# 24 turns of the identity ahead of x1's turn on TensorE

## The diff under test

Ahead of x1's turn, TensorE turns the identity 24 times into the eight 128x128 places of ps_T, three times over. The waits for the readers of ps_T now stand first, then the 24 turns, then the wait for x1. x1's turn then overwrites all of it.

```diff
             def x1_turn(m, i, par):
-                pe.wait_ge(s["x1_ready"], m + 1)
                 after(pe, "hhi_ready", m + 3)
                 after(pe, "hlo_ready", m + 3)
+                for c in range(C):
+                    for j in range(3 * J):
+                        pe.transpose(ps_T[:, c, j % J * P:(j % J + 1) * P], ident[:, :], ident[:, :])
+                pe.wait_ge(s["x1_ready"], m + 1)
                 for j in range(J):
                     for c in range(C):
                         last = pe.transpose(ps_T[:, c, j * P:(j + 1) * P], x1[:, j, c * P:(c + 1) * P], ident[:, :])
                 last.then_inc(s["x1T_done"], 1)
```

## What the kernel has to compute

```python
h = _layernorm(x) * (1 + ca) + sa
q, k, v = jnp.split(h @ Wqkv + bqkv, 3, axis=-1)
q = q / norm(q); k = k / norm(k)
kv = jnp.sum(k * v, axis=-2, keepdims=True)
x = x + ga * ((q * kv) @ Wout + bout)              # this is x1
h = _layernorm(x) * (1 + cb) + sb
scores = softmax(h @ router_w)
expert_weights, top_experts = jax.lax.top_k(scores, 2)
# each expert: gelu(h @ w1) @ w2, at most 1024 tokens for each choice
x = x + gb * (weighted sum of the experts + bias)
```

## The kernel as it stood

| | before |
|---|---|
| median of 3 runs | 1212.31 us |
| profiled execution, own time | 1212.11 us |
| its span | 1210.4 us |
| mean granted TensorE clock | 0.950 |
| TensorE matmul busy | 1113.9 us (92%), 7158 instructions |
| TensorE weight load busy | 1000.6 us (83%) |
| VectorE busy | 623.3 us (51%) |
| ScalarE busy | 563.1 us (47%) |
| GpSimd busy | 618.4 us (51%) |

### Its profile

One profiled execution on the slowest core, in us unless ns is written; L12 is line 12 of the kernel. 1 busy time (PEld: TensorE's weight loads), 2 busy tenths in 40 slices (PEclk: granted clock), 3 DMA queues, 4 the chain that ended last, 5 costly groups with the idle time before them and its releaser, 6 DMA issues.

```text
span 1210.4 us, 19252 instructions
## 1 busy us (share of the span) xinstructions
PE 1113.9 (92%) x7158; PEld 1000.6 (83%) x7158; DVE 623.3 (51%) x1519; ACT 563.1 (47%) x901; POOL 618.4 (51%) x661
## 2 busy tenths in 40 slices
PE   7999899989899439999999999999999999999995
PEld 5878787878788428999999999999999999999995
DVE  6677767776677424434434533543443444443332
ACT  4665566556655125444434434534433543443340
POOL 1034443344335553374574674664755755755745
PEclk9988999999889559999999999999999999999998
DMA  8997566556765442332432432332432332322312
GB/s 298 345 314 156 130 182 147 133 142 177 176 150 146 109 159 65 131 118 73 148 106 85 145 105 87 131 121 89 138 111 80 129 130 81 103 87 83 101 57 70
DMA packets 55581, 161.53 MB, mean 133 GB/s; under 512 B 11317, under 2 KB 19976, under 8 KB 53440
## 3 DMA queue, kind: packets, MB, share of 16 engines
q0 software_dynamic: 29184, 83.40, 25.1%
q1 hardware_dynamic: 26304, 76.91, 19.1%
HBM read 101.61 MB, written 67.83 MB: 140 GB/s over the span
## 4 chain that ended last, share of the span: by engine, by line
PE 62%; DMA 0%; DVE 0%; issue 0%; ACT 0%; POOL 0%; POOLq 0%
PE ps_y L1230 10%; PE ps_y L1232 10%; PE ps_y L1231 10%; PE ps_h L1216 10%; PE ps_h L1218 10%; PE ps_h L1217 10%; PE ps_x L1202 2%; DMA xin<-expert_in 0%; DVE xT_lo L1254 0%; ACT xT_hi L1159 0%; POOL out_dram L1129 0%; DVE y L1280 0%; DVE y L1287 0%; POOLq L1129 0%
## 5 line engine op out<-in xcount | busy, mean ns | idle before, releaser
L1269 DVE TENSOR_TENSOR g_lo<-g,g_hi 128x1024 fp32r<-128x1024 f32 x128 | 157.0, 1226 | 409.7 <-ACT g_hi L1178 409.7
L1174 ACT ACTIVATE g<-ps_h 128x1024 f32<-128x1024 f32 x128 | 131.5, 1027 | 413.4 <-PE ps_h L1218 413.4
L1230 PE MATMUL ps_y<-w_hi,g_hi 128*128 128x256 f32 x1024 | 291.6, 285 | 0.7 <-issue 0.7
L1232 PE MATMUL ps_y<-w_hi,g_lo 128*128 128x256 f32 x1024 | 288.5, 282 | 0.0
L1231 PE MATMUL ps_y<-w_lo,g_hi 128*128 128x256 f32 x1024 | 287.9, 281 | 0.0
L1129 POOL DMA_INDIRECT out_dram<-y,ids x128 | 136.5, 1066 | 207.5 <-DVE y L1287 173.7
L339 POOL DMA_INDIRECT expert_in<-h,row x128 | 128.1, 1001 | 196.1 <-DVE h L916 134.7
L1216 PE MATMUL ps_h<-xT_hi,w_hi 128*128 128x512 f32 x512 | 203.3, 397 | 2.5 <-DVE xT_lo L1254 2.5
L1218 PE MATMUL ps_h<-xT_hi,w_lo 128*128 128x512 f32 x512 | 203.0, 396 | 0.0
L1217 PE MATMUL ps_h<-xT_lo,w_hi 128*128 128x512 f32 x512 | 202.4, 395 | 0.0
L1230 PEld LDWEIGHTS ps_y<-w_hi,g_hi 128*128 128x128 f32 x1024 | 192.8, 188 | 4.9 <-issue 0.8
(11 more groups left out here) (174 smaller groups left out, 1748.7 us busy)
## 6 DMA issues: line engine op xcount, KB each, us to landing
expert_in<-zeros SPq DMA_DIRECT2D x16, 1040.0 KB, 16.2
xin<-expert_in SPq DMA_DIRECT2D x32, 520.0 KB, 3.7
w_raw<-in_L_ffn_w SPq DMA_DIRECT2D x16, 1024.0 KB, 5.9
xt<-in_L_attn_x SPq DMA_DIRECT2D x16, 512.0 KB, 5.4
xt<-gates_dram POOLq DMA_DIRECT2D x16, 512.0 KB, 9.7
out_dram<-x SPq DMA_DIRECT2D x16, 512.0 KB, 3.6
out_dram<-gates_dram POOLq DMA_DIRECT2D x16, 512.0 KB, 7.7
gates<-gates_dram SPq DMA_DIRECT2D x16, 384.0 KB, 6.7
```

The source lines that it names most:

```text
L1174: act.activation(g[:, q % 2], ps_h[:, q % 2], ACT.Gelu_apprx_tanh).then_inc(g_ready, 1)
L1230: pe.matmul(to, g_hi[:, par, f, rows], w2_hi[:, w, f], start=(f == 0), stop=False)
L1232: last = pe.matmul(to, g_lo[:, par, f, rows], w2_hi[:, w, f], start=False, stop=(f == FC - 1))
L1269: dve.tensor_tensor(g_lo[:, m % 2, 2 * q:2 * q + 2], g[:, q % 2], g_hi[:, m % 2, 2 * q:2 * q + 2].bitcast(F32), ALU.subtract).then_inc(glo ...
```

## On the chip

Change in run time: -1.2%.

| | before | after |
|---|---|---|
| median | 1212.74 us (4 runs, 1211.1 to 1214.13) | 1198.01 us (4 runs, 1196.43 to 1199.46) |
| profiled execution, own time | 1212.11 us | 1199.46 us |
| its span | 1210.4 us | 1197.8 us |
| mean granted TensorE clock | 0.950 | 0.970 |
| TensorE matmul busy | 1113.9 us | 1135.7 us |

The ratio of after to before is 0.9879, 95% interval [0.9861, 0.9897]: about 15 us faster. TensorE's matmul side is busy 22 us longer and the kernel is shorter.

The account below looks back on a forecast made before the run. The prediction took a loop through TensorE and VectorE as the bound, with VectorE ending TensorE's waits and a lowered clock behind them. 1212 - 20 (clock) + 7 (batches without a wait) = 1199 us, range 1183 to 1220 us.

Parts of the forecast that it names:

- The gap is free: TensorE's wait for VectorE's x1, 2.9 us in each of 12 batches: 24 identity turns of 2.8 us nearly fill it.
- pipeline's fill: In the 24 identity turns: counted once, so they take 2.8 us rather than 3.2 us.
- The clock's loss is 20 us: TensorE, 60 to 360 us: mean clock 0.91 loses 27 us of work, about 23 on the path, 20 us back.
- The four other batches pay 7 us: Batches without such a wait pay up to 2.8 us each, full gaps perhaps 0.1: 9 us at most, 7 taken.
- Turns of the identity do not keep the clock up: 1232 us: Strongest rival, in the gaps: 24 low-clock turns take 5.1 us, 13 us over half the batches; slower by over 0.3%: 0.23.
- VectorE holds the loop at its old length: near 1210 us: Milder rival: clock stays, but VectorE's chain, near full from 165 us, keeps time near 1210 us; within 0.3%: 0.12.
- the sum: Whole kernel: 1212 us less 20 us of clock won back plus 7 us for batches without a wait, 1199 us.

## Looking back

### Why the prediction was right

The main cause of the result, 1198.0 us against 1212.7, is TensorE's granted clock. Before the change TensorE ran out of work for 2.8 us in 12 of 16 batches while it waited for x1, which VectorE writes; the clock fell from 1.00 to 0.50 of full speed in that wait or just behind it (by slices of 0.5 us, from 2.4 us ahead of its end to 0.3 us behind it; in the batch of the earlier trace rows between 174.0 and 174.5 us, with the end at 174.43), and x1's turn and the first q products ran at the low one, there until 177.5 us. With the 24 turns it reads 1.00 throughout from 60 to 360 us: x1's turn takes 1.09 us and not 1.97, and a batch takes 22.6 us and not 24.3. With the turns in those 12 batches alone the kernel takes 1192.0 us, 20.9 us less than before. The order of the waits, which the change also turns round, has no part in the gain: with that alone changed the kernel takes 1214.6 us against 1212.9.

- **The gap is free.** It was forecast that 24 turns take 2.8 us and fit into a gap of 2.9 us. They take 2.82 us, and x1's turn starts 4.68 us after the start of the kv sums with and without them. What ends the wait is VectorE's own chain, which does not move: it starts on x1 2.96 us after the start of the kv sums in both traces. The forecast's "pipeline's fill" is seen in the times of the turns, 1.09 us for 8, 1.51 for 12 and 2.82 for 24: 0.11 us for each turn and 0.2 us once.
- **The clock's loss is 20 us.** From a mean clock of 0.91 over 300 us, 27 us of work was taken as lost, 23 on the path and 20 to be had back. With the turns in the 12 batches that have a gap, 20.9 us come back (18 to 22 by the interval). The steps from 27 to 23 and to 20 were rough, and the runs bear out their result and not each of them. Between the two traces it is 19.0 us over the 11 periods between those batches, and the clock reads 1.00 from 60 to 360 us.
- **The four other batches pay 7 us.** With the turns in these four alone the kernel takes 7.6 us more than before (6 to 10); taking them out of the changed kernel saves 6.0 us. The two traces show +2.4, +2.3 and +1.4 us at batches 0, 14 and 15, and +0.3 at batch 13, where the low clock that has gone from behind batch 12 pays for most of it. The forecast named 9 us as the most; its own terms give 10.6: three batches at 2.8 us, a last one at 2.8 less its wait of 1.8, and 12 times 0.1.
- **Turns of the identity do not keep the clock up: 1232 us.** This was the strongest rival of the forecast. They do keep it up (1.00 from 60 to 360 us). But a fill of as many instructions, as long, with one column each in place of 128, does not (0.92 over the same stretch): that kernel takes 1226.7 us. That this is near 1232 us is chance. The rival put 13 us into the 12 batches with a gap, and there the one-column fill cost nothing (266.4 us from x1's turn of batch 1 to that of batch 12, against 267.3 before); what it cost, it cost in the other four. The rival's price also mixes two measures: 0.13 us for a turn at full clock is the duration of eight, 1.07 us, over eight; by the same measure a turn at the low clock is 1.97 us over eight, 0.25 us and not 0.21. No run has 24 turns at the low clock throughout; the runs show x1's eight turns there, with the next instruction 1.62 us behind the first of them (174.43 to 176.05 us before), 0.20 us a turn.
- **VectorE holds the loop at its old length: near 1210 us.** This was the milder rival. VectorE does not hold it. Of 22.9 us that VectorE waited for the logits between 60 and 345 us, 5.8 us are left: it had the slack that the faster TensorE needed.
- **What the sum left out.** Two terms, which nearly cancel in the traces: 2.7 us lost ahead of the first identity turn, where a dip of the clock fell otherwise, and 2.1 us gained behind the last x1 turn, where the router's last product now runs at full clock (PEclk 1.00 and not 0.50, 1.95 us and not 3.58). The first is not the change's doing: the instructions up to there are the same in every kernel tried, and in the seven other traces the kv sums of batch 0, the last work ahead of that turn, start 2.0 to 3.3 us earlier. That the two nearly cancel, and that the forecast of 1199 us is only 1 us off, is in part luck. And the forecast leaned on the turns nearly filling the gap, which is not needed: with 12 turns and 1.46 us of the gap idle a batch still takes 22.5 us, and the kernel takes 1193.0 us.

### What to carry to other kernels

In this kernel a wait of TensorE that VectorE ended cost twice: 2.8 us by itself, and 1.7 us more in each batch by the low clock that came with it. In another kernel, compare the duration of the same instructions behind the wait and far from it (1.97 against 1.07 us for eight turns) before calling the wait free. Here a fill of 128-column turns into a tile that is overwritten anyway won the second part back at no cost where the wait was real, and cost 2.3 to 2.4 of its 2.8 us where there was none: put it only in the iterations that wait, and use no more of it than holds the clock (24 turns everywhere took 1198.0 us, 12 everywhere 1193.0, 24 only where there is a wait 1192.0; the last two do not differ clearly). Read such a gain as a change of the period of a batch, since single dips elsewhere shift a trace by some 3 us.

### What the runs showed of the hardware

- In the run with 24 one-column calls TensorE's clock fell under an unbroken stream of instructions. With 48 one-column instructions in the gap, PE and its weight loads were busy in every microsecond from 165 to 180 us, and the clock went from 1.00 to 0.50 between 173 and 174 us.
- A product with f32 operands and one column was two instructions and two weight loads for each call (24 calls, 48 instructions); a turn of 128x128 in f32 was one.
- In this place a one-column f32 instruction took as long as a turn of 128 columns: 24 of each took 2.82 us at full clock. In both rows each of the 24 has a weight load of 128x128 (24 LDWEIGHTS in 2.69 us for the turns, in 2.76 us for the one-column instructions).
